# Routing of the first mixture layer taken out of the attention loop, ternary rounding spread over the expert blocks

## The diff under test

The first half of the first mixture's routing leaves the attention loop: only the row statistics of groups 0 to 2 and one normalisation are done near its end, and everything else follows the attention, in one series for both halves. `route` is split into `weigh` (the weight of the choice) and `place_rows` (the place of the row); for the last mixture, whose routing stays in the loop, `weigh` now stands before the last concatenation. The context sum moves from the fourth turn of the attention to the end of the routing. The ternary rounding becomes a generator that issues one VectorE operation in each block's step, with its scratch in other tiles. The order of the setup jobs around `counts` is changed, and GpSimd does two operations of the layer after in another order.

```diff
--- before.py
+++ after.py
@@ -464,7 +464,7 @@
-        MIDDLE, LATE = NAMES.index("gate3T"), NAMES.index("w1in")
+        MIDDLE, LATE = NAMES.index("batch"), NAMES.index("w1in")
@@ -793,9 +793,7 @@
                         project_out(a, odd - 2)
-                    if begin:
-                        if a == 0:
-                            pe.wait_ge(ld_prep, PREP)
+                    if begin == "moe3":
                         rows_in(begin, 0)
@@ -812,9 +810,9 @@
                     project_out(a, even)
+                    if begin == "moe3":
+                        counts(begin, 0)
                     apply_probs(odd)
-                    if begin:
-                        counts(begin, 0)
                     if w < 6:
@@ -1035,9 +1033,15 @@
                 if kind == "moe0":
+                    pe.wait_ge(ld_prep, PREP)
+                    for g in range(2):
+                        rows_in(kind, g)
+                    for g in range(2):
+                        logits(kind, g)
                     rows_in(kind, 2)
...
                     logits(kind, 2)
+                    counts(kind, 0)
                     logits(kind, 3)
@@ -1328,8 +1332,9 @@
                 if kind == "moe0":
-                    logits_in(kind, 2)
-                    logits_in(kind, 3)
+                    for g in range(GROUPS):
+                        logits_in(kind, g)
+                    weigh(kind, 0)
                     later_jobs(FIRST, MIDDLE)
@@ -1356,7 +1361,6 @@
                     act(gated[0][:, 0:1], minus_half[:, 0:1], ACT.Gelu)
-                    ac.wait_ge(tern_ready, 2)
                 blocks(kind)
@@ -1467,7 +1471,7 @@
                     subtract(2 * cg + 3)
-                    if a in ROUTED_AFTER and w == 5:
+                    if a == 2 and w == 5:
                         rows_known(ROUTED_AFTER[a], 0)
@@ -1493,8 +1497,8 @@
                     lin_rstd(0)
+                    lin_term(0)
                     lin_rstd(1)
-                    lin_term(0)
                     lin_term(1)
@@ -1513,12 +1517,17 @@
                 m = MOE[kind]
-                rows_known(kind, 2)
-                pool.wait_ge(pad_out[m], 16 * EMPTIES)
-                first = 2
-                send(kind, m, 0, 0, first)
-                rows_known(kind, 3)
-                send(kind, m, 0, first, RT_T)
+                if kind == "moe0":
+                    for g in range(GROUPS):
+                        rows_known(kind, g)
+                    pool.wait_ge(pad_out[m], 16 * EMPTIES)
+                    send(kind, m, 0, 0, RT_T)
+                else:
+                    rows_known(kind, 2)
+                    pool.wait_ge(pad_out[m], 16 * EMPTIES)
+                    send(kind, m, 0, 0, 2)
+                    rows_known(kind, 3)
+                    send(kind, m, 0, 2, RT_T)
                 send(kind, m, 1, RT_T, TILES)
@@ -1587,29 +1596,35 @@
                 own(nc.vector.tensor_reduce(s[:, 0:n], w3, axis=AX_X, op=ALU.add, apply_absolute_value=True))
+                yield
                 own(ts_(s[:, 0:n], s[:, 0:n], 1.0 / width, 1e-5, ALU.mult, ALU.max))
                 own(ts_(s[:, 4:4 + n], s[:, 0:n], 0.5, None, ALU.mult))
+                yield
                 half = s[:, 4:4 + n].unsqueeze(2).broadcast_to([P, n, width])
-                t3 = hT[:, 1, :].rearrange("p (n d) -> p n d", n=n)
-                c3 = hT[:, 0, :].rearrange("p (n d) -> p n d", n=n)
+                t3 = routed[2].rearrange("p (n d) -> p n d", n=n)
+                c3 = routed[3].rearrange("p (n d) -> p n d", n=n)
                 own(tt(t3, w3, half, ALU.is_gt))
+                yield
                 own(stt(c3, w3, -1.0, half, ALU.mult, ALU.is_gt))
+                yield
                 own(tt(t3, t3, c3, ALU.subtract))
+                yield
                 own(tt(t3, t3, w3, ALU.subtract))
+                yield
                 own(tt(t3, t3, w3, ALU.add))
+                yield
                 tt(out.rearrange("p (n d) -> p n d", n=n), t3, s[:, 0:n].unsqueeze(2).broadcast_to([P, n, width]),
                    ALU.mult).then_inc(tern_ready, 1)
-            def ternary_in():
+                yield
+            def ternary():
                 v.wait_ge(ld_fc, 16)
-                bitlinear(fc_raw[:, :, :].rearrange("p a b -> p (a b)"), row_scale, FT, P,
-                          tern[:, :, :].rearrange("p a b -> p (a b)"))
-            def ternary_out():
+                yield from bitlinear(fc_raw[:, :, :].rearrange("p a b -> p (a b)"), row_scale, FT, P,
+                                     tern[:, :, :].rearrange("p a b -> p (a b)"))
                 v.wait_ge(tern_ready, 1)
-                bitlinear(proj_raw[:, :], row_scale, 1, FF, proj_raw[:, :])
+                yield from bitlinear(proj_raw[:, :], row_scale, 1, FF, proj_raw[:, :])
@@ -1759,32 +1774,38 @@
                         residual(a, odd - 2)
-                    if w == 7 and a in ROUTED_AFTER:
-                        statistics(ROUTED_AFTER[a], 2)
+                    if w == 7 and a == 2:
+                        statistics("moe3", 2)
                     concat(a, even)
-                    if w == 7 and a in ROUTED_AFTER:
-                        choose(ROUTED_AFTER[a], 0)
+                    if w == 7 and a == 2:
+                        places("moe3")
+                        choose("moe3", 0)
+                    if w == 7 and a == 0:
+                        statistics("moe0", 0)
                     if w < 7:
...
                     residual(a, even)
+                    if w == 7 and a == 2:
+                        weigh("moe3", 0)
+                    if w == 7 and a == 0:
+                        statistics("moe0", 1)
                     concat(a, odd)
...
                         normalise_rows(w + 4, cg + 4)
-                    if w == 3 and a == 0:
-                        nc.vector.tensor_reduce(ctx_sum[:, :], ctxT[:, :].rearrange("p (b s) -> p b s", b=B), axis=AX_X, op=ALU.add)\
-                          .then_inc(ctx_summed, 1)
-                    if w == 4 and a in ROUTED_AFTER:
-                        statistics(ROUTED_AFTER[a], 0)
-                        statistics(ROUTED_AFTER[a], 1)
-                    if w == 6 and a in ROUTED_AFTER:
-                        places(ROUTED_AFTER[a])
-                        normal(ROUTED_AFTER[a], 0)
-                        normal(ROUTED_AFTER[a], 1)
-                if a in ROUTED_AFTER:
-                    route(ROUTED_AFTER[a], 0)
+                    if w == 4 and a == 2:
+                        statistics("moe3", 0)
+                        statistics("moe3", 1)
+                    if w == 6 and a == 2:
+                        normal("moe3", 0)
+                        normal("moe3", 1)
+                if a == 0:
+                    statistics("moe0", 2)
+                    normal("moe0", 0)
+                elif a == 2:
+                    place_rows("moe3", 0)
                 else:
@@ -1912,9 +1933,9 @@
-            def route(kind, h):
-                n, R = CHOICES[kind], TILES // RT_T * MOE[kind] + h
+            def weigh(kind, h):
+                R = TILES // RT_T * MOE[kind] + h
                 ts = slice(RT_T * h, RT_T * (h + 1))
@@ -1928,6 +1949,11 @@
                     own(tt(pay[:, ts, :, D], pw[:, :, :], psum8[:, :].unsqueeze(2).broadcast_to([P, RT_T, 2]), ALU.mult))
+            def place_rows(kind, h):
+                n, R = CHOICES[kind], TILES // RT_T * MOE[kind] + h
+                ts = slice(RT_T * h, RT_T * (h + 1))
                 if h == 0:
@@ -1973,7 +1999,7 @@
                     v.wait_ge(ld_moe0, 16 * 9)
-                    v.wait_ge(tern_ready, 2)
+                    rounding = ternary()
@@ -1999,8 +2025,13 @@
                         result((q - 1) % NX, s - 1)
+                    if kind == "moe0" and lo >= 0:
+                        next(rounding, None)
                 staggered(nb, step)
+                if kind == "moe0":
+                    for _ in rounding:
+                        pass
@@ -2038,33 +2069,38 @@
                 m = MOE[kind]
-                side = kind == "moe3"
                 statistics(kind, 3)
-                if side:
+                if kind == "moe0":
+                    normal(kind, 1)
+                    places(kind)
+                    normal(kind, 2)
+                    normal(kind, 3)
+                    for h in range(2):
+                        choose(kind, h)
+                        weigh(kind, h)
+                        place_rows(kind, h)
+                    nc.vector.tensor_reduce(ctx_sum[:, :], ctxT[:, :].rearrange("p (b s) -> p b s", b=B), axis=AX_X, op=ALU.add)\
+                      .then_inc(ctx_summed, 1)
+                    block_table(kind, m)
+                else:
                     side_gate(0, 0)
                     side_gate(0, 1)
-                normal(kind, 2)
-                if side:
+                    normal(kind, 2)
                     side_gate(0, 2)
```

(15 more changed lines are left out.)

## The computation

```python
x = x + _L0_xattn_ref(_layernorm(x), ctx_1024, ctx_1024, mask, Wq, bq, Wk, bk, Wv, bv, Wo, bo)
x = x + _L0_ffn_ref(_layernorm(x), Wr, br, W1, W2)
x = x + _L1_xattn_ref(_layernorm(x), ctx_1024, W, b)
x = x + _L1_ffn_ref(_layernorm(x), fast_b, w_fc, w_proj, u, v, gate)
...
# _L0_ffn_ref: one of 8 experts for each of the 2048 rows
route = jax.nn.sigmoid(x @ Wr + br)
max_prob, max_ind = jnp.max(route, axis=1, keepdims=True), jnp.argmax(route, axis=1)
for e in range(8):
    out = out + (max_ind == e)[:, None] * (jax.nn.gelu(x @ W1[e], approximate=False) @ W2[e])
out = out * max_prob
...
# _L1_xattn_ref: a linear layer on x, and a term of each batch from the sum of the context
part1 = jnp.einsum('bld,ed->ble', x1, W1)
part2 = jnp.einsum('bld,ed->be', x2, W2) / x2.shape[1]
...
# _L1_ffn_ref: both weights are rounded to -1, 0, 1 times a scale of each row
scale = jnp.clip(jnp.mean(jnp.abs(w_latent), axis=1, keepdims=True), 1e-05, None)
tern = jnp.clip(jnp.round(w_latent / scale), -1.0, 1.0)
w = w_latent + (tern - w_latent)
return x @ (w * scale).T
```

## Baseline

| | before |
|---|---|
| median of 3 executions | 638.53 us (634.03 to 645.76) |
| the profiled execution | 632.43 us |
| its span | 630.6 us |
| mean granted TensorE clock | 0.875 |
| TensorE busy | 499.1 us (79%) |
| VectorE busy | 371.7 us (59%) |
| ScalarE busy | 280.4 us (44%) |
| GpSimd busy | 353.6 us (56%) |

### Its profile

How to read it: one execution, slowest core, us unless ns; L and a number is a source line. 1 busy time by engine, 2 the same in 40 slices (tenths; PEclk the granted TensorE clock), 3 DMA queues, 4 the chain that set the end, 5 groups by cost and what they waited for, 6 DMA issues and landing times.

```text
span 630.6 us, 14451 instructions
## 1 busy us (share of the span) xinstructions
PE 499.1 (79%) x4993; PEld 382.4 (61%) x4993; DVE 371.7 (59%) x1103; ACT 280.4 (44%) x587; POOL 353.6 (56%) x373
## 2 busy tenths in 40 slices
PE   4699968590999478969997797698888997699980
PEld 3387757460998346737776475377777663466650
DVE  3568778667343477647777335657777664244333
ACT  2366444121343122336776444577765341255540
POOL 2878463445354343189975224788875377255560
PEclk9799897755999659979999799689989798799995
DMA  7499995037121699992000000458440011122217
GB/s 190 106 265 153 182 180 80 14 68 142 51 64 39 187 212 182 179 158 38 3 2 3 2 0 1 68 76 125 71 68 2 19 51 52 52 73 75 77 50 200
DMA packets 120112, 56.09 MB, mean 89 GB/s; under 512 B 48373, under 2 KB 117300, under 8 KB 120043
## 3 DMA queue, kind: packets, MB, share of 16 engines
q1 hardware_dynamic: 111211, 46.71, 41.1%
q0 software_dynamic: 3584, 6.36, 3.2%
q10 hardware_dynamic: 5248, 2.11, 2.1%
HBM read 28.99 MB, written 27.21 MB: 89 GB/s over the span
## 4 chain that ended last, share of the span: by engine, by line
PE 49%; issue 15%; POOL 11%; DVE 10%; DMA 7%; ACT 7%; SPq 1%; POOLq 0%; ACTq 0%; DVEq 0%
PE psT L371 5%; PE psC L961 5%; POOL dispatched L1511 4%; PE psO L742 4%; PE psS L850 4%; PE psS L934 4%; PE psS L701 3%; PE psC L742 3%; PE psS L718 3%; ACT pT L1144 3%; PE psT L866 3%; PE psL L371 2%; POOL work L1410 2%; DMA work<-dispatched 2%; PE psS L936 2%
## 5 line engine op out<-in xcount | busy, mean ns | idle before, releaser
L1410 POOL TENSOR_TENSOR work<-work,mx 128x1024 f32<-128x1024 f32 x48 | 90.5, 1903 | 47.2 <-DVE mx L1677 47.2
L1511 POOL DMA_INDIRECT results<-work x64 | 62.4, 975 | 68.8 <-DVE work L1993 48.8
L1511 POOL DMA_INDIRECT dispatched<-pay,slot x48 | 47.6, 991 | 37.9 <-issue 21.4
L1144 ACT ACTIVATE pT<-psT 128x512 f32<-128x512 f32 x96 | 52.9, 595 | 35.7 <-PE psT L371 35.6
L371 PE MATMUL psT<-first_tab,work 128*128 128x128 f32 x384 | 57.1, 298 | 5.9 <-ACT work L1137 5.8
L1137 ACT ACTIVATE work<-work 128x1024 f32<-128x1024 f32 x48 | 50.9, 1061 | 16.9 <-POOL work L1410 16.9
L371 PEld LDWEIGHTS psT<-first_tab,work 128*128 128x128 f32 x384 | 48.6, 155 | 12.8 <-ACT work L1137 8.0
L1677 DVE TENSOR_REDUCE mx<-work 128x16 f32<-128x1024 f32 x48 | 56.1, 1208 | 0.2
L961 PE MATMUL psC<-expert_w,hT 128*128 (+1 forms) x352 | 53.8, 286 | 2.2 <-DVE work L1993 2.2
L961 PEld LDWEIGHTS psC<-expert_w,hT 128*128 128x128 f32 (+1 forms) x352 | 44.2, 191 | 7.0 <-issue 3.5
L718 PE MATMUL psS<-k_heads,qT 32*64 32x256 f32 x384 | 32.7, 438 | 15.1 <-issue 8.0
(11 more groups left out here) (323 smaller groups left out, 1223.0 us busy)
## 6 DMA issues: line engine op xcount, KB each, us to landing
dispatched<-pad_row SPq DMA_DIRECT2D x16, 1105.0 KB, 19.8
pay<-in_fside_Bx16xSxS SPq DMA_DIRECT2D x32, 256.0 KB, 5.6
work<-dispatched SPq DMA_DIRECT2D x64, 65.0 KB, 1.9
pay<-results SPq DMA_DIRECT2D x12, 256.0 KB, 4.4
expert_w<-in_L_ffn_W SPq DMA_DIRECT2D x1, 2048.0 KB, 8.8
expert_w<-in_L_ffn_W SPq DMA_DIRECT2D x8, 256.0 KB, 6.2
tok_in<-batch_scratch ACTq DMA_DIRECT2D x2, 512.0 KB, 8.1
results<-work POOLq DMA_INDIRECT x64, 2.7
```

Source lines behind the costliest of these rows:

```text
L1144: act(pT[i % 2][:, 4 * half:4 * half + 4, :].rearrange("p j q -> p (j q)"), psT[:, half, :], ACT.Copy).then_inc(a_pc, 1)
L1410: nc.gpsimd.tensor_tensor(sc[m], sc[m], mx[m][:, :].unsqueeze(2).broadcast_to([P, H, S]), ALU.subtract).then_inc(a_sub, 1)
L1511: nc.gpsimd.indirect_dma_start(dst, bass.IndirectOffsetOnAxis(ap=places, axis=0), src, None, bounds_check=limit, oob_is_err=False).then_in ...
```

## On the chip

Slower: a run takes 1.3% more time than it did.

| | before | after |
|---|---|---|
| median of 20 executions | 637.84 us (632.02 to 645.76) | 648.53 us (639.13 to 654.14) |
| ratio after to before | | 1.0133, 95% interval 1.0098 to 1.0167 |
| span of the profiled execution | 630.6 us | 643.1 us |
| mean granted TensorE clock | 0.875 | 0.867 |
| TensorE busy | 499.1 us | 510.6 us |

A forecast was written before the change was run, and what follows sets the result against it. Before the first expert blocks it took routing on VectorE, then sixteen GpSimd scatters, as the bound, and TensorE as pacing the blocks. 638.5 + 0.5 (scatters) + 1 (rounding) = 640 us, between 630 and 649.

The forecast's parts named there:

- The step that failed: Expert blocks, VectorE: a rounding operation of 0.69 us almost fits the idle 0.40 + 0.72 us; 18 at 0.05 make 1 us.
- The rounding was off the path where it stood before: Ahead of the expert blocks, VectorE: blocks do not wait for the rounding; taking it out frees almost nothing by itself.
- The attention gets shorter by 4 to 5 us: First attention: its last residual, at 118.20 us before, comes 4 to 5 us earlier, near 114.
- the row statistics and the context sum: First attention loop: without these on the chain to the next scores' evacuation, 3 to 4 us less.
- the last turn: First attention: first-half routing leaves, two row statistics and a normalisation replace it on VectorE; 1 us gained.
- The scatters start later and swallow it: After first attention: scatters wait for the 12 us routing series; places known at about 126 us, not 118; half a microsecond lost.
- the last scatter: GpSimd, before the blocks: last of sixteen issued near 126 + 1 + 15 x 1.3 = 146.5 us.
- The slower outcome that I had named: TensorE-paced blocks: whole 0.69 us added per rounding operation, 12.4 us, scatters 3 us later: 654 us; 10% for over 2% slower.

## Afterwards

### Why the prediction was nearly right on the time and wrong on the blocks

The forecast was 640 us, no change, in a range of 630 to 649. The time was 648.53 us, at the upper edge, and the change was slower by 1.3%, beyond its uncertainty. That the time still fell into the range is owed to the width of the range: the blocks cost 6.4 us where I had booked 1.

**The main cause of the slowdown is the rounding in the expert blocks.** The 24 blocks took 49.8 and 50.1 us from the first to the last result, against 43.3 and 43.6 before: 6.4 us of the measured 8.5. With the rounding alone spread over the blocks of the old kernel the ratio was 1.0126 and the blocks took 49.9 us; with only the rounding put back in one piece, they took 43.3 us.

**The step that failed** was the price of a rounding operation in a block. I took the two idle stretches of VectorE around a weight copy, 0.40 and 0.72 us, held them against the operation's 0.69 us, and booked 0.05 us for each of 18, 1 us in all. The blocks with a full operation in fact took about 2.3 to 2.4 us, not 1.9. The 0.40 us I rightly did not spend, as it is a fetch of an expert number from SBUF; but I took it for the whole fetch. The whole is about 0.77 us, of which some 0.37 us lay hidden under the result operation ahead of it. The rounding operation's completion wait took that cover away. So the operation cost 0.69 us, plus 0.37 us of fetch laid bare, plus 0.25 us of a slower copy: 1.3 us. As the block grew by 0.4 us only, the loop absorbed the other 0.9 us (0.72 us of waiting for TensorE, and 0.2 us by which neighbouring operations overlap in VectorE's row). Moving only the wait, by one block, shows that the wait is needed for the loss: with all operations in place and as long as before, the copy followed with no idle time, the blocks took 43.5 us, and the kernel took 0.9980 of the time of before. The length is needed too: with the wait kept and the operation cut to 8 columns, the blocks took 44.4 us. In both kernels the copy was fast again, at 0.42 to 0.45 us, so the share of the slower copy in the 0.4 us stays open.

**The rounding was off the path where it stood before.** That held. Its last operation there ended at 153.91 us and the first product of the blocks began at 157.21. With the rounding alone taken out of that place and into the blocks, the first result came at 162.4 us, against 162.1 and 160.1 before. From VectorE's timeline and the chain of waits of the kernel before:

```profile
153.22 0.69 DVE L1601 TENSOR_TENSOR proj_raw<-hT,row_scale 128x512 f32<-128x512 f32 x1
...
157.21 1.73 PE psS L934 x8
```

**The attention gets shorter by 4 to 5 us.** From the first to the last residual it took 79.5 and 76.2 us before, 72.0 and 71.2 after, 6.2 us less in the mean. The direction was right, but the parts were not: I had counted 3 to 4 us for the row statistics and the context sum and 1 us for the last turn. Over the two residuals of the turn with the statistics the loop took 10.9 us in both profiles of before and 9.2 in both of after, a gain of 1.7 us. Over the two around the context sum it took 12.6 and 10.7 us before, 10.7 and 10.1 after, but 11.9 to 12.8 in the kernels with the late wait, with the short operations and with the rounding in one piece, which had no context sum there either, so no gain is shown for it. From behind the statistics to the last residual it took 27.0 and 25.5 us before, 23.1 and 22.8 after: most of the gain, 3.3 us, lay where the routing had left the loop.

**The scatters start later and swallow it.** I had 12 us from the last residual to the places and 1 us to the first scatter; it was 14.3 us in every kernel with the routing behind the attention. I put the last scatter at 146.5 us; it was at 145.6 and 148.7, against 146.2 and 144.5 before, 1.8 us later in the mean. This is where the attention's gain went. GpSimd needs 1.3 us for a scatter, and eight of the sixteen had been hidden under the routing of the second half.

**The slower outcome that I had named** was each rounding operation adding its full 0.69 us, 12.4 us in all. It was the right place and twice the measured 6.4 us.

**Left open.** The second attention took 67 us in both profiles of the changed kernel and 62 us in both of before, with TensorE's clock at 0.50 in its last turns. But it also took 67 us in the kernel with the late wait, which was as fast as before, so it can't be what tells the two apart. What share of the measured 8.5 us is its own was not settled; the profiles' spans differ by 12.5 and 17.8 us, more than the timed executions do. In the first pair, 6.4 of the 12.5 us lie in the blocks, 5.2 in the second attention and 0.9 ahead of the first result.

### What to carry to other kernels

Idle time of an engine between two operations is not free for a third of the same length: look for what happens in the engine's queue there. Here a fetch of a register lay partly under the operation ahead of it, and a completion wait put between them laid it bare; place the wait where its result is needed, not behind the operation. And before work is moved out of a loop to shorten it, look at what that work starts: here it fed a 20 us series of scatters on another engine, and the 6 us that the loop gained went into starting them later.

### What the runs showed of the hardware

A completion wait between two VectorE operations costs little where no fetch follows: in the kernel before, with the rounding in one piece, the operation at 141.41 us took 0.69 us and the next one began at 142.14, 0.04 us after its end.

```profile
142.14 0.69 DVE L1597 SCALAR_TENSOR_TENSOR hT<-fc_raw,row_scale 128x512 f32<-128x512 f32 x1
```

Where no wait stood between two operations, as between the rounding and the copy with the late wait, the second began 0.08 us before the end of the first (182.50 against 181.90 + 0.68). The Trainium skill, VectorE: DVE Perf Modes, section "The DRAIN you can't avoid", says that a semaphore behind each of a series of operations costs nothing extra. The trace agrees for such a series to about 0.1 us. Ahead of a register fetch the same wait is dear: VectorE idled for 0.77 us behind a 0.68 us operation with it, and not at all behind the same operation without it; behind a result operation of 0.35 us without a wait it idled for 0.40 us.

The weight copy took 0.43 us in all 24 blocks of the kernel before, where none began during a scatter of GpSimd. In the kernel after, all eleven copies that began 0.52 to 0.55 us after the start of a scatter took 0.67 to 0.70 us, as here (all engines, in order of time):

```profile
187.29 0.97 POOL L1515 DMA_INDIRECT results<-work  x1 [1.34 <-DVE work L2019]
...
187.82 0.69 DVE L2008 COPY hT<-expert_w 128x512 f32 x1 [0.77 <-PE psS L932]
```

One that began 0.2 us after a scatter (182.79 behind 182.59) took 0.43 us, and so did one that began 0.41 us after, in the kernel with the short operations. That the scatter slows the copy was argued from such pairs and not tested by itself. The Trainium skill, SBUF — State Buffer, section "Who interferes with whom", says that a copy of VectorE in a two-port mode and GpSimd's work share a port pair, and that the later one waits for the earlier. The slower copies agree with it; the fast one 0.2 us behind a scatter's start shows that an overlap with the scatter's row in the trace is not enough.
